# Expert results scattered to token order during the tile stage of a one-layer mixture-of-experts kernel

**Profile.** How to read it: one execution, slowest core, us unless ns; L and a number is a source line. 1 busy time by engine, 2 the same in 40 slices (tenths; PEclk the granted TensorE clock), 3 DMA queues, 4 the chain that set the end, 5 groups by cost and what they waited for, 6 DMA issues and landing times. The chain is left out here.

```text
span 1669.2 us, 25180 instructions
## 1 busy us (share of the span) xinstructions
PE 1130.7 (68%) x7074; PEld 647.1 (39%) x7075; DVE 1111.1 (67%) x3140; ACT 652.1 (39%) x1551; POOL 385.7 (23%) x404
## 2 busy tenths in 40 slices
PE   0222236788888889889889889889685788885000
PEld 0222222334444444444444444444343566664000
DVE  8999537567777777877877777877435344443444
ACT  1010011455555555555555555555461333332000
POOL 0000022102122222222212212211111122223776
PEclk9966567899999999999999999999897899999555
DMA  3000142223223223224223233322421434433676
GB/s 140 26 26 26 39 95 75 67 73 101 64 86 103 65 82 106 69 77 106 72 84 96 74 86 81 86 73 72 121 89 59 131 126 128 130 126 110 204 203 175
DMA packets 116837, 156.48 MB, mean 94 GB/s; under 512 B 31361, under 2 KB 94977, under 8 KB 116737
## 3 DMA queue, kind: packets, MB, share of 16 engines
q1 hardware_dynamic: 80432, 89.16, 20.0%
q0 software_dynamic: 15360, 41.96, 7.9%
q10 hardware_dynamic: 20944, 24.12, 4.4%
HBM read 89.46 MB, written 65.14 MB: 93 GB/s over the span
## 5 line engine op out<-in xcount | busy, mean ns | idle before, releaser
L1080 DVE TENSOR_REDUCE mx<-bank 128x1 f32<-128x384 f32 x768 | 409.6, 552 | 223.2 <-PE bank L1320 216.0
L709 ACT ACTIVATE EX<-bank 128x384 f32<-128x384 f32 x768 | 370.8, 493 | 402.7 <-PE bank L1333 387.8
L1320 PE MATMUL bank<-KO,QO 96*128 96x384 bf16 x768 | 262.2, 344 | 73.7 <-DVE mx L1080 38.1
L1333 PE MATMUL bank<-QO,KO 99*128 99x384 bf16 x768 | 258.0, 338 | 29.7 <-ACT EX L709 26.0
L1344 PE MATMUL bank<-EX,VP 128*32 128x384 f32 x1536 | 174.1, 527 | 0.8 <-ACT EX L709 0.8
L583 POOL DMA_INDIRECT x_d<-xn,pos x96 | 93.6, 974 | 287.7 <-DVE pos L1036 263.4
L1320 PEld LDWEIGHTS bank<-KO,QO 96*128 96x128 bf16 x768 | 76.7, 100 | 198.9 <-DVE mx L1080 86.8
L1404 PE MATMUL bank<-moe_arena 128*128 x448 | 119.1, 389 | 39.5 <-issue 22.2
L565 POOL TENSOR_TENSOR R<-RC 128x768 f32<-128x768 f32 x32 | 47.0, 1468 | 424.9 <-DVE RC L944 424.9
L1214 PE MATMUL bank<-ssm_arena 64*64 64x64 f32 x1024 | 38.9, 248 | 143.3 <-DVEq L867 143.3
L1152 DVE SCALAR_TENSOR_TENSOR moe_arena<-moe_arena,bank 128x128 f32<-128x128 f32 x112 | 32.2, 287 | 131.3 <-ACT moe_arena L764 131.3
(11 more groups left out here) (187 smaller groups left out, 1962.6 us busy)
## 6 DMA issues: line engine op xcount, KB each, us to landing
qk_d<-TQ SPq DMA_DIRECT2D x64, 288.0 KB, 2.7
moe_arena<-x_d SPq DMA_DIRECT2D x112, 128.0 KB, 2.0
y_d<-moe_arena POOLq DMA_DIRECT2D x112, 128.0 KB, 2.0
QO<-qk_d SPq DMA_DIRECT2D x64, 192.0 KB
KO<-qk_d SPq DMA_DIRECT2D x64, 192.0 KB
QO<-qk_d SPq DMA_DIRECT2D x64, 96.0 KB
KO<-qk_d SPq DMA_DIRECT2D x64, 96.0 KB
h_d<-h ACTq DMA_DIRECT2D x16, 384.0 KB, 2.6
```

Source lines behind the costliest of these rows:

```text
L709: S.activation(EX[:, i % EXN, :], PB[(UNITS * n + i) % 2][:, 0:T], ACT.Exp).then_inc(exp_done, 1)
L1080: V.tensor_reduce(mx[:, t, h:h + 1], PA[(UNITS * b + i) % 3][:, 0:T], AX.X, ALU.max, negate=True)\
L1320: PE.matmul(PA[w % 3][:, 0:T], QO[b % 2][0:OPS, h, t * P:(t + 1) * P], KO[b % 2][0:OPS, h, :], start=True, stop=True).then_inc(a_full, 1)
L1333: PE.matmul(PB[w % 2][:, 0:T], KO[b % 2][0:OPS + 3, h, t * P:(t + 1) * P], QO[b % 2][0:OPS + 3, h, :], start=True, stop=True).then_inc(b_f ...
```

**Old kernel.**

| | before |
|---|---|
| median of 3 runs | 1667.46 us (1661.37 to 1670.16) |
| profiled execution, its own time | 1670.89 us |
| its span in the trace | 1669.2 us |
| busy: PE, DVE, ACT, POOL | 1130.7, 1111.1, 652.1, 385.7 us |
| tile stage, from about 1299 us to 1534 us | 235 us for 112 tiles |
| last stage, from about 1536 us to the end | 133 us for 48 steps |

**Reference program.**

```python
flat = x.reshape(N, 256)                                   # N = 16 * 384 = 6144 tokens
topk_scores, topk_idx = top_k(flat @ router_w.T + router_bias, 2)
share = softmax(topk_scores)                               # 2 weights of each token
hidden = silu(flat @ gate_proj[e]) * (flat @ up_proj[e])   # 16 experts, width 128
down = hidden @ down_proj[e]
out = h + sum over the 2 chosen e of share * down[e]
out = out + (silu(flat @ sh_gate.T) * (flat @ sh_up.T)) @ sh_down.T
```

**Modification.** The tile stage's POOL now does the reordering: during the attention stage it scatters, beside each batch's rows, the number of the row that each expert result has to go to (`home_d`). In the tile stage SP also loads the 128 numbers of the tile, POOL copies them, and an indirect DMA scatters the tile to token order in `y_d`. The 6.3 MB of `h2` are fetched to SBUF by POOL's queue before its first tile. The last stage has 12 chunks: each partition holds 48 consecutive tokens, reads 8 KB of expert rows per chunk and writes 4 KB of output.

```diff
@@ constants and buffers
-        y_d = nc.dram_tensor("y_d", (NTILE * P, D), f32, kind="Internal").ap()
+        y_d = nc.dram_tensor("y_d", (TOPK * NB * T + XROWS, D), f32, kind="Internal").ap()
+        home_d = nc.dram_tensor("home_d", (XROWS, 1), u32, kind="Internal").ap()
+        share_d = nc.dram_tensor("share_d", (NB * T, TOPK), f32, kind="Internal").ap()
@@ SP, at the start
+            sp.dma_start(x_d[NE * REG:XROWS, :], zero_rows).then_inc(home_set, 16)
+            sp.dma_start(homes[:], home_rows).then_inc(s_const, 16)
+            sp.dma_start(home_d.rearrange("(a b) o -> a (b o)", a=P), spare_rows.rearrange("(a b) o -> a (b o)", a=P)).then_inc(home_set, 16)
@@ SP, tile stage
                         sp.wait_ge(t_full[0], tv_(t, 1 - TG))
+                        pass_on(sp)
+                        sp.wait_ge(xi_done, tv_(t, 1 - TG))
...
                     sp.dma_start(xb[t[1] % TG], x_d[bass.ds(r, P), :]).then_inc(x_in[t[1] % TG], 16)
+                    sp.dma_start(xm[t[1] % TG][:], home_d[bass.ds(r, P), :]).then_inc(xm_in[t[1] % TG], 16)
@@ SP, last stage
-            sp.wait_ge(h2_out, 16 * NB)
-
-            def mix(t):
-                if t[0] is not None:
-
-                    sp.wait_ge(mix1, tv_(t, 1 - TG))
-                sp.dma_start(hb[t[1] % TG], h2_d.rearrange("b t d -> (b t) d")[bass.ds(index(t) * P, P), :])\
-                    .then_inc(h_in[t[1] % TG], 16)
-
-            in_fours(mix, NB * TT, sp)
+            sp.wait_ge(share_out, 16)
+            sp.dma_start(share[:], share_d.rearrange("(p j) k -> p j k", p=P)).then_inc(share_in, 16)
             for n in range(TG):
-                sp.wait_ge(out_st[n], 16 * NB * TT // TG)
+                sp.wait_ge(y_out[n], 16 * NTILE // TG)
+            rows = y_d[0:TOPK * NB * T, :].rearrange("(p j k) d -> p j k d", p=P, k=TOPK)
+            for c in range(CHUNKS):
+                if c >= 3:
+                    sp.wait_ge(mix2, CHUNK * (c - 2))
+                sp.dma_start(ya[c % 3], rows[:, c * CHUNK:c * CHUNK + CHUNK, :, :]).then_inc(y_in[c % 3], 16)
@@ POOL, attention stage
                 pool.wait_ge(pos_ready, b + 1)
                 pass_on(pool)
+                if b == 0:
+                    pool.wait_ge(home_set, 32)
+                for j in range(SLOTS):
+                    pool.indirect_dma_start(home_d[:, :], bass.IndirectOffsetOnAxis(ap=pos[:, j:j + 1], axis=0),
+                                            homes[:, b * SLOTS + j:b * SLOTS + j + 1], None).then_inc(home_scat, 16)
@@ POOL, tile stage and last stage
+            pool.wait_ge(post_dve, POST_STEPS)
+            pool.wait_ge(h2_out, 16 * NB)
+            for c in range(CHUNKS):
+                pool.dma_start(kept[:, c * CHUNK:c * CHUNK + CHUNK, :],
+                               h2_d.rearrange("b t d -> (b t) d").rearrange("(p j) d -> p j d", p=P)
+                               [:, c * CHUNK:c * CHUNK + CHUNK, :]).then_inc(h_in, 16)
+
             def store(t):
 
-
-                pool.wait_ge(yb_done, tv_(t, 1))
-                pass_on(pool)
-                pool.dma_start(y_d[bass.ds(index(t) * P, P), :], yb[t[1] % TG]).then_inc(y_out[t[1] % TG], 16)
-
-            in_fours(store, NTILE, pool)
-            for n in range(TG):
-                pool.wait_ge(y_out[n], 16 * NTILE // TG)
-
-            def mix(t):
-
-                pool.wait_ge(pr_done, tv_(t, 1))
-                pass_on(pool)
-                for k in range(TOPK):
-                    pool.indirect_dma_start(ya[t[1] % TG][k], None, y_d[:, :],
-                                            bass.IndirectOffsetOnAxis(ap=pr[t[1] % TG][:, k:k + 1], axis=0))\
-                        .then_inc(y_in[t[1] % TG], 16)
-
-            in_fours(mix, NB * TT, pool)
+                if in_range(t, 0, NTILE):
+                    pool.wait_ge(xm_in[t[1] % TG], ring(t))
+                    if not in_range(t, 0, TG) or t[0] is not None:
+                        pool.wait_ge(y_out[t[1] % TG], ring(earlier(t, TG)))
+                    pass_on(pool)
+                    G.tensor_copy(xi[t[1] % TG][:], xm[t[1] % TG][:]).then_inc(xi_done, 1)
+                s = earlier(t, 3)
+                if in_range(s, 0, NTILE):
+                    pool.wait_ge(xi_done, tv_(s, 1))
+                    pass_on(pool)
+                    pool.wait_ge(yb_done, tv_(s, 1))
+                    pass_on(pool)
+                    pool.indirect_dma_start(y_d[:, :], bass.IndirectOffsetOnAxis(ap=xi[s[1] % TG][:, 0:1], axis=0),
+                                            yb[s[1] % TG], None).then_inc(y_out[s[1] % TG], 16)
+
+            in_fours(store, NTILE, pool, 3)
@@ DVE, before the tile stage
-            shp = [P, NB * SLOTS, NE]
-            po(V.tensor_tensor(ohall, erow[:, 0:1, :].to_broadcast(shp), ef_all[:].unsqueeze(2).to_broadcast(shp), ALU.is_equal))
-            po(V.tensor_tensor(ohall, ohall, first.unsqueeze(1).to_broadcast(shp), ALU.mult))
-            po(V.tensor_reduce(ef_all[:], ohall, AX.X, ALU.add))
-            po(V.tensor_tensor(posy.bitcast(u32), pos_all[:], ef_all[:], ALU.subtract))
@@ DVE, last stage
+            dve.wait_ge(share_in, 16)
+            dve.wait_ge(h_in, 16 * CHUNKS)
+            for c in range(CHUNKS):
+                dve.wait_ge(y_in[c % 3], 16 * (c // 3 + 1))
+                if c >= 3:
+                    dve.wait_ge(out_st[c % 3], 16 * (c // 3))
+                for j in range(CHUNK):
+                    k = c * CHUNK + j
+                    V.scalar_tensor_tensor(kept[:, k, :], ya[c % 3][:, j, 0, :], share[:, k, 0:1], kept[:, k, :],
+                                           ALU.mult, ALU.add).then_inc(mix1, 1)
+                for j in range(CHUNK):
+                    k = c * CHUNK + j
+                    dve.wait_ge(mix1, k + 1)
+                    V.scalar_tensor_tensor(ob[c % 3][:, j, :], ya[c % 3][:, j, 1, :], share[:, k, 1:2], kept[:, k, :],
+                                           ALU.mult, ALU.add).then_inc(mix2, 1)
@@ ACT, last stage
-            in_fours(mix, NB * TT, act)
+            token_rows = out.rearrange("b t d -> (b t) d").rearrange("(p j) d -> p j d", p=P)
+            for c in range(CHUNKS):
+                act.wait_ge(mix2, CHUNK * (c + 1))
+                act.dma_start(token_rows[:, c * CHUNK:c * CHUNK + CHUNK, :], ob[c % 3]).then_inc(out_st[c % 3], 16)
```

More of the change, by code:

```diff
@@ L38 @@
 REG = NB * T + P
-XROWS = NE * REG + P
+XROWS = NE * REG + NE * P
 NTILE = NB * T * TOPK // P + NE
@@ L42 @@
 TG = 4
+CHUNK = 4
+CHUNKS = NB * TT // CHUNK
 POST_STEPS = 23
-OUT_STEPS = 3 + 19 + 6 + 2 + 4
+OUT_STEPS = 3 + 19 + 6 + 2 + 2
 LN_STEPS = 19 + 1
@@ L86, in build @@
           router_w, router_bias, up_proj, gate_proj, down_proj, sh_gate, sh_up, sh_down,
-          rope_tables, identity, prefix, expert_rows, out):
+          rope_tables, identity, prefix, expert_rows, home_rows, spare_rows, zero_rows, out):
     f32, f32r, bf16, i32, u32 = (mybir.dt.float32, mybir.dt.float32r, mybir.dt.bfloat16, mybir.dt.int32,
@@ L118, in build @@
         topv = sb("topv", [P, NB * TT, 2])
-        pos_all = sb("pos_all", [P, NB * SLOTS])
-        ef_all = sb("ef_all", [P, NB * SLOTS])
+        homes = sb("homes", [P, NB * SLOTS], u32)
+        share = sb("share", [P, NB * TT, TOPK])
         pfx = sb("pfx", [P, 2, P])
-        erow = sb("erow", [P, 4, NE])
+        erow = sb("erow", [P, 5, NE])
         tabc = sb("tabc", [P, 2])
@@ L209, in build @@
         th, sg, hd, hT = ([take(ED, "p (e) -> p e") for _ in range(2)] for _ in range(4))
[L210 to L213, removed]
         zero = take(D, "p (d) -> p d")
-        ohall = take(NB * SLOTS * NE, "p (j e) -> p j e", e=NE)
-        posy = take(NB * SLOTS, "p (j) -> p j")
+        kept = take(NB * TT * D, "p (j d) -> p j d", d=D)
         assert at[0] <= 32512
-        pr = [sb(f"pr{n}", [P, TOPK], u32) for n in range(TG)]
+        at[0] = 0
+        ya = [take(CHUNK * TOPK * D, "p (j k d) -> p j k d", k=TOPK, d=D) for _ in range(3)]
+        ob = [take(CHUNK * D, "p (j d) -> p j d", d=D) for _ in range(3)]
+        assert at[0] <= weights_words
+        xm = [sb(f"xm{n}", [P, 1], u32) for n in range(TG)]
+        xi = [sb(f"xi{n}", [P, 1], u32) for n in range(TG)]
         prm = h1[:, :, :].rearrange("p t d -> p (t d)")
@@ L291, in build @@
         y_out = [sem(f"y_out{n}") for n in range(TG)]
-        pr_done = sem("pr_done")
-        y_in = [sem(f"y_in{n}") for n in range(TG)]
-        h_in = [sem(f"h_in{n}") for n in range(TG)]
+        home_set = sem("home_set")
+        home_scat = sem("home_scat")
+        xm_in = [sem(f"xm_in{n}") for n in range(TG)]
+        xi_done = sem("xi_done")
+        share_out, share_in = sem("share_out"), sem("share_in")
+        y_in = [sem(f"y_in{n}") for n in range(3)]
+        h_in = sem("h_in")
         mix1, mix2 = sem("mix1"), sem("mix2")
         passed = {eng: sem(f"passed_{n}") for eng, n in ((nc.sync, "sp"), (nc.gpsimd, "pool"), (nc.vector, "dve"))}
```

(51 more changed lines are left out.)

**Effect.** Slower: a run takes 8.7% more time than it did.

| | before | after |
|---|---|---|
| median | 1666.89 us (1661.37 to 1670.16, 4 runs) | 1810.71 us (1807.1 to 1814.9, 4 runs) |
| ratio after to before, 95% interval | | 1.0874 (1.085 to 1.0897) |
| profiled execution, its own time | 1670.89 us | 1807.1 us |
| its span in the trace | 1669.2 us | 1805.2 us |

The change makes the kernel 144 us slower.

The account below looks back on a forecast made before the run. PE and its issue were taken to pace the tile stage before, POOL's wait for one scatter in flight after the change. Sum: 1667 - 61 (last stage) + 123 (turns) + 8 + 8 (start) + 5 (clock) = 1750 us, range 1698 to 1795.

Parts of the forecast that it names:

- A turn limited by the landing of the one transfer in flight: Tile stage: POOL waits for each scatter's landing, so a turn takes about 3.2 us against PE's 2.1, 123 us more.
- The clock of PE: Tile stage: with PE waiting about half of the time its clock may fall to 0.5, adding 5 us.
- The last stage: End of the kernel: moving 18.9 MB in place of 25.2 MB takes 72 us against 133 us, 61 us saved.
- The way to the tile stage: Before the tiles: six index scatters ahead of the last row scatters add 8 us, the residual sums 8 us.
- The way to the other side: Tile stage: a lone scatter lands well before 2.4 us, the stage keeps 235 us, kernel about 1620 us; chance of faster 0.08.

**Why the direction was right and the loss was 1.7 times the forecast.**

**The main cause.** The forecast was 1750 us (1698 to 1795), 83 us slower; measured are 1810.7 us, 144 us slower. The changed kernel keeps one transfer of results in flight. POOL's turn waits until the previous tile's scatter has landed, copies 128 indices, and only then issues the next scatter. This takes 3.76 us a tile (420.8 us for 112 tiles), where the kernel before took 2.11 us (236.0 us). With POOL's two steps exchanged, so that the scatter is issued ahead of the wait, and no work taken out, the tile stage took 272.3 us, and the kernel 1667.1 us in place of 1810.7. With the order kept and a linear store in place of the scatter, the stage still took 372.1 us. So of the 184.8 us that the stage lost, 148.5 us go with the order alone; it isn't mainly the scattering that costs.

**A turn limited by the landing of the one transfer in flight: the mechanism was right, the turn was sized 15% too small.** This is the step that failed. I had 2.4 us of landing and 0.8 us from there to the next issue, 3.2 us. The scatter landed in 2.7 us (median of 112), then 0.1 us passed to the copy, and copy, waits and gap took 0.93 us: 3.75 us. So about half of the error lies in the landing and half in POOL's own part. A 0.55 us error in one turn is 62 us over 112 turns, and it alone carries the time out of the range. The landing was taken from row scatters of the attention stage, six in a row at 1.27 us. In the tile stage an index load and a tile load are issued in every turn. The traces put the 0.3 us there: after SP's last load the remaining scatters landed in 2.4 us, and with the linear store in the same order the landing fell from 2.3 to 2.0 us at that point. Which of the two loads does it no run separates, but the kernel before has the tile loads alone, and its linear stores landed in 2.0 us. The Trainium skill (DMA: Bandwidth & Descriptors, "Anatomy of one DMA") gives a DMA issued by GpSimd a fixed 2.0 us, most of it the wait for the write's receipt from the target memory. Its fit of 2.0 us plus size over 436 GB/s makes an estimate of 2.3 us for 128 KB: the linear store agrees with it beside the index loads (2.3 us) and is below it without them (2.0 us), the scatter is above it with 2.4 to 2.7.

**The clock of PE: no separate cost seen.** I added 5 us for a clock at 0.5. The granted clock in the tile stage was 0.87 on average, between the two levels of 1.2 and 2.4 GHz, and PE was idle for over a third of the stage behind POOL. A turn of 3.75 us over 112 tiles is the whole 420 us, so nothing was left for the clock.

**The last stage: the saving was right in kind, sized too small.** I expected 72 us for 18.9 MB, at 287 GB/s taken from the old stage's rate and busy share, and thus 61 us saved. It took 51.1 us, 82.4 us less than before. The engines moved 406 GB/s at a busy share of 1.00, so the rate scaled up from the old stage's 1 KB rows didn't hold for the new stage's runs of 4 to 8 KB. The 21 us more that were saved here hide as much of the other terms' errors, and that is luck. The Trainium skill (DMA: Bandwidth & Descriptors, "Bandwidth", its measured table) has 341 GB/s for single loads of 1 MB issued by GpSimd and 425 GB/s for 16 MB; this stage, with reads of 1 MB and writes of 0.5 MB in flight together on other queues, lies between them.

**The way to the tile stage: 16 us expected (8 for the index scatters, 8 for the residual sums), 33.6 us measured.** 3.2 us of it is the later tile table. The other 30.4 us have three parts in the traces. The first padding write is issued 9.2 us later behind the table: the six index scatters push the last row scatters back by 7.6 us, and added alone to the kernel before they made this stretch 9.8 us longer. From that issue to the first tile load's it is 22.1 us in place of 8.2: the 6.3 MB of residual sums, issued just before, share the DMA engines with the 16 padding writes for which all tiles wait, and these took 11 us to land in place of 2.5 to 2.7. From there to PE's first tile it is 9.5 us in place of 2.2: in that time ACT's store of the tokens' expert shares, 6144 pieces of 8 bytes that the prediction has no term for, keeps the DMA engines busy, for about 6 us at 10 GB/s or less. With the sums held back behind the padding, the padding landed in 2.7 to 2.9 us, but the tiles started only 5.4 us sooner, because the first tile loads then took 15.2 us (median of seven) behind that store and the sums; the kernel took 1812.4 us, no gain. With the index scatters behind the row scatters the first tile came 12.9 us sooner. What the store of the shares alone costs no run shows.

**The index scatters in the attention stage: left out of the sum.** The 96 added index scatters are 93 us of POOL's time, and the sum had nothing for them but the last six. Added alone to the kernel before they cost 33 us (1698.2 against 1665.0). A trace puts 11 us of that before the tile table, half of it where ACT's issue of the expert weights takes 6.2 us instead of 1.5, and 10 us between the table and the first tile. In the changed kernel's own trace the table comes only 3.2 us late; that execution is the fastest of its four, and in the traces of its four variants the table comes 7.7 to 11.3 us later than in the kernel before. So 3.2 us is at the low end of this cost.

**The way to the other side (a lone scatter lands well before 2.4 us): it didn't happen.** The lowest of 112 landings was 2.4 us, and the stage took 420.8 us, not 235.

**The sum.** Expected were -61 + 128 + 16 = +83 us (last stage, tile stage with 5 us for the clock, way to it); measured in the traces are -82.4 + 184.8 + 33.6 = +136.0 us. The idea of the change isn't what failed. With the order of two steps exchanged its 82 us from the last stage just pay for the rest: 42.8 us from the table to the first tile against 11.4, a tile stage of 272 against 236 us, and the later table. Whether the 36 us left in that tile stage can be had by more buffers for the indices wasn't tried; POOL still waited 42.6 us there for landings, in 24 of 112 turns.

**What to carry to other kernels.**

Where one engine both issues transfers and waits for them, write down for each wait which issue it follows: a ring of four is worth nothing if the wait for slot t-4 stands between issue t-4 and issue t-3. Size such a turn as landing plus everything from the landing to the next issue, from this very transfer if there is one, since each tenth of a microsecond counts once per tile. And when transfers are moved to "idle" DMA time, look for the small ones behind them on which everything waits, and count pieces as well as bytes: by the trace a store of 48 KB in 8-byte pieces stood in the way of the first tiles here.

**What the runs showed of the hardware.**

- An indirect DMA of 128 values of 4 bytes kept POOL as long as one of 128 rows of 1 KB: 0.96 us for an index scatter, 0.96 us for a row scatter.
- A store of 48 KB in 8-byte pieces took 26.8 us to land. In 7.5 us of that time its queue sent 3716 packets with 0.03 MB, the DMA engines were busy, and four tile loads of 128 KB took 7.9 us (median) in place of 2.1.
- A 128 KB transfer from POOL landed 0.3 us sooner once the loads beside it had ended: the scatter in 2.4 us after 2.7, the linear store in 2.0 us after 2.3.
- ACT's queue took 1.5 us to issue the second load of expert weights in the kernel before and 6.2 us with six index scatters added ahead of POOL's six row scatters, though the two engines use different queues.
- The last stage ran at 406 GB/s and a DMA share of 1.00 with 4 to 8 KB runs, against 204 GB/s at a share of 0.71 with 1 KB rows.
